# A gated graph network on one core: where the final adds, a layer norm's statistics and half of the candidate's state part stand in an item

## The chip, the cores and the metric

The kernel runs on one core of a Trainium2 chip. The metric is the device time of one execution in microseconds (us). The engines of the core are named as the profile names them: PE (matmul), PEld (its weight loads), DVE (vector), ACT (scalar), POOL (GpSimd), SP (the queue that issues all DMAs here).

## The reference

`x` is 32 graphs of 512 nodes with 256 features, `adj` the 32 adjacency matrices of 512 x 512. Each graph gets a layer norm with ReLU, then three layers of a gated recurrent unit whose input is the aggregate over neighbours, and the result is added to `x`.

```python
A = (adj != 0)
h = maximum(layernorm(x), 0)
for i in range(3):
    m = einsum('bnd,de->bne', h, weight[i])
    aggr = einsum('bst,bsd->btd', A, m)
    gi = aggr @ w_ih.T + b_ih
    gh = h @ w_hh.T + b_hh
    r = sigmoid(i_r + h_r)
    z = sigmoid(i_z + h_z)
    n = tanh(i_n + r * h_n)
    h = (1 - z) * n + z * h
return x + h
```

## The kernel before

Work goes by **items**. An item is one layer of one graph. Graphs are taken in 16 pairs `p`; the six items of a pair are q = 0 to 5, with layer `l = q // 2` and graph of the pair `m = q % 2`. So the two graphs alternate, and the state that item q makes is read by item q + 2. Pair 0 and pair 15 are written out, pairs 1 to 14 are a loop. There is no scheduler: each engine has its own list of instructions, written out in `item(p, q, first, last)` of that engine, and semaphores (`wait_ge`, `then_inc`) tie the lists together. The order of the calls in `item` is the order on the engine.

Each operand of a matmul is split into a high and a low half in f16 (`_hi` by ACT, `_lo` by POOL as the rest), and a product is three matmuls: hi x hi, lo x hi, hi x lo.

An item on **PE** is, in this order: the aggregate `agg_ps` (16 matmuls, lines 981 and 983); the first block product into `a_ps`; the candidate's state part, first half, into `hn_ps[0]` (`candidate`, lines 939 to 941); the fifth block product into `p_ps` (operands `t_hi`, `t_lo`; `block_product`, lines 956 to 960; it signals `m5_ready`); the candidate's state part, second half, into `hn_ps[1]`; the candidate's input part into `in_ps`; a block product into `b_ps` (`u2_ready`); the one into `a_ps` that ends the r gate of the first half of the nodes (`r1_ready`); the one into `p_ps` that ends it for the second half (`r2_ready`), which waits for DVE's shared sum; a third part into `b_ps` (`u3_ready`); the candidate's input part, second half, into a bank of `agg_ps`; and the last product into `b_ps` (operands `t_hi`, `wx_hi`; `z1_ready`), which waits for `z2_ready`.

The parts of the gates that meet in DVE's item: `t32_sum`, `low_agg`, `renew` of the item before (line 755, the new state), `t4_sum` (line 717), then in some items the final adds, the layer norm's statistics or a mask; then the **shared sum** `p_ps <- b_ps + m5_sb` (line 788, it waits for `u2_ready` and for ACT's copy of the fifth product `m5_copied`); then the sum into `z2_sb` (line 801, tiles `stage<-b_ps,stage`, after `u3_ready`); then `gate_n` (729), `pre_n` (736), `t1_sum` of the item that follows (702) and `weigh` (742, 747).

The **final adds** are `add_out(p - 1, m)`: line 685, two instructions, each adding one 128-column half of a graph's last state (`ln_y`, summed by POOL in `fin_sum`, line 457) to the input already in `x_out`. They run one pair late, in the items q = 1 (graph 0) and q = 2 (graph 1), and SP's `store` waits for them.

The **statistics** of a graph of the next pair are `ln_statistics` (line 656) ahead of the shared sum, `ln_mean_var` and `ln_eps` (660, 663) behind it, POOL's `rstd` (line 413) behind its last low half of the item, and DVE's `ln_offset` (666, 672) ahead of `t1_sum`. Before the change graph 0's stand in q = 2 and graph 1's in q = 3; ACT uses them in q = 3 and q = 4.

POOL's item: `t_low` (line 439) twice, `state_lo` of the item before (427, `hT_lo`), `t_low` again, `rstd`, `fin_sum` in q = 0 and 1, in q = 0 and 5 also `sum_h0` (421, `hT`), which `t1_sum` needs, and `t1_low` (433). ACT's item copies the fifth product with line 567 (`stage<-p_ps`) and then makes the high half of the new state (528).

## Time and profile before

| | |
|---|---|
| median of 3 runs | 1880.1 us (1866.57 to 1891.6) |
| profiled execution | 1882.45 us, its span 1880.5 us |
| PE busy | 1772.4 us (94%) |
| DVE busy | 1440.8 us (77%) |
| ACT busy | 1166.4 us (62%) |
| POOL busy | 1068.8 us (57%) |
| mean granted clock of PE | 0.976 |

The span is the time from the first to the last instruction of the profiled execution; 1.95 us of its time lie outside. "Granted clock" is the share of full speed that PE's clock was given; it is either full (2.4 GHz) or half (1.2 GHz), and a number between them is a mean over a stretch. A matmul's end in the trace is modelled, and successive matmuls overlap in it; distances between starts are what PE needs.

### The profile page before, as it was taken

The numbers are of one execution on the slowest core, as the hardware profiler recorded it, in microseconds if no ns is written. First come the engines' busy times: TensorE is split into PE (matmuls) and PEld (weight loads), VectorE is DVE, ScalarE is ACT, GpSimd is POOL, SyncE is SP. The second block draws the span as 40 slices with busy tenths as digits, with TensorE's granted clock in tenths as the row PEclk, the third lists the DMA queues.
The fourth block names the chain that finished last, engine by engine and source line by source line (L and its number), as shares of the span: only waits on it lengthen the run. The fifth ranks groups of instructions, "written<-read, shape, count | busy, mean of one in ns | idle before, by whom it ended". The sixth has DMA issues, their size and how long they took to land.

```text
span 1880.5 us, 32350 instructions
## 1 busy us (share of the span) xinstructions
PE 1772.4 (94%) x12007; PEld 1190.5 (63%) x12007; DVE 1440.8 (77%) x1919; ACT 1166.4 (62%) x2012; POOL 1068.8 (57%) x626
## 2 busy tenths in 40 slices
PE   8799999999899999999999999998999999999997
PEld 5566665666566666566666666665666665666665
DVE  6787878778587787878777778786787878777776
ACT  5676665765557666575665757655576565766655
POOL 3657465664556656566474655645556474665643
PEclk9999999999899999999999999998999999999999
DMA  4433333332333324232333242423424242332231
GB/s 140 99 71 92 78 67 101 73 95 67 67 103 73 95 72 107 56 88 80 93 86 88 60 109 67 100 67 57 112 68 101 67 95 72 78 89 67 46 79 45
DMA packets 337776, 153.57 MB, mean 82 GB/s; under 512 B 270656, under 2 KB 321088, under 8 KB 337728
## 3 DMA queue, kind: packets, MB, share of 16 engines
q1 hardware_dynamic: 337728, 152.88, 32.9%
q8 instruction: 36, 0.59, 0.1%
q14 instruction: 12, 0.10, 0.0%
HBM read 69.47 MB, written 16.78 MB: 46 GB/s over the span
## 4 chain that ended last, share of the span: by engine, by line
PE 67%; DVE 18%; issue 9%; ACT 5%; POOL 1%; DVEq 0%; DMA 0%; SPq 0%; POOLq 0%
PE agg_ps L981 6%; PE agg_ps L983 6%; DVE x_out L685 6%; PE b_ps L956 5%; PE b_ps L960 5%; PE b_ps L958 5%; PE p_ps L956 4%; PE p_ps L960 4%; PE p_ps L958 4%; PE hn_ps L940 3%; PE hn_ps L939 3%; PE hn_ps L941 3%; PE a_ps L956 3%; PE a_ps L958 3%; PE a_ps L960 3%
## 5 line engine op out<-in xcount | busy, mean ns | idle before, releaser
L439 POOL TENSOR_TENSOR t_lo<-t_sb,t_hi 128x512 f16<-128x512 f32 x288 | 437.1, 1532 | 315.7 <-ACT t_hi L538 315.7
L433 POOL TENSOR_TENSOR t_lo<-t_sb,t_hi 128x512 f16<-128x512 f32 x96 | 155.7, 1622 | 404.0 <-ACT t_hi L533 404.0
L981 PE MATMUL agg_ps<-mask,nat_hi 128*128 128x512 f16 x768 | 294.9, 384 | 13.1 <-issue 10.7
L983 PE MATMUL agg_ps<-mask,nat_lo 128*128 128x512 f16 x768 | 295.0, 384 | 0.0
L801 DVE TENSOR_TENSOR stage<-b_ps,stage 128x512 f32<-128x512 f32 x96 | 66.4, 691 | 296.3 <-PE b_ps L960 296.3
L427 POOL TENSOR_TENSOR hT_lo<-hT,hT_hi 128x1024 f16<-128x1024 f32 x95 | 232.8, 2450 | 15.2 <-ACT hT_hi L528 6.0
L538 ACT ACTIVATE t_hi<-t_sb 128x512 f16<-128x512 f32 x288 | 169.3, 619 | 81.7 <-DVE t_sb L711 81.5
L590 ACT ACTIVATE n_sb<-n_sb,bih_sb,gate_unscale 128x512 f32<-128x512 f32 x192 | 145.8, 806 | 79.5 <-DVE n_sb L736 79.5
L747 DVE TENSOR_TENSOR r_sb<-z_sb,r_sb 128x1024 f32<-128x1024 f32 x96 | 170.6, 1777 | 29.2 <-ACT z_sb L549 28.9
L956 PE MATMUL p_ps<-agg_hi,form_hi 128*128 128x256 f16 x384 | 111.7, 291 | 72.7 <-DVE p_ps L788 72.7
L755 DVE SCALAR_TENSOR_TENSOR hT<-n_sb,r_sb 128x1024 f32<-128x1024 f32 x96 | 178.4, 1858 | 0.0
L528 ACT ACTIVATE hT_hi<-hT 128x1024 f16<-128x1024 f32 x95 | 100.4, 1057 | 120.0 <-DVE hT L755 120.0
L543 ACT ACTIVATE r_sb<-p_ps,bsum,gate_unscale 128x256 f32<-128x256 f32 x192 | 97.8, 560 | 108.7 <-PE p_ps L960 108.7
L549 ACT ACTIVATE z_sb<-stage,bsum,gate_unscale 128x256 f32<-128x256 f32 x192 | 104.9, 593 | 95.3 <-DVE stage L801 95.3
L543 ACT ACTIVATE r_sb<-a_ps,bsum,gate_unscale 128x256 f32<-128x256 f32 x192 | 97.4, 557 | 99.7 <-PE a_ps L960 99.5
L939 PE MATMUL hn_ps<-hT_hi,wh_hi 128*128 128x512 f16 x384 | 145.8, 380 | 0.0
L940 PE MATMUL hn_ps<-hT_lo,wh_hi 128*128 128x512 f16 x384 | 145.8, 380 | 0.0
L941 PE MATMUL hn_ps<-hT_hi,wh_lo 128*128 128x512 f16 x384 | 145.7, 379 | 0.0
L729 DVE SCALAR_TENSOR_TENSOR n_sb<-hn_ps,bhn,r_sb 128x512 f32<-128x512 f32 x192 | 134.4, 742 | 2.7 <-ACT r_sb L543 2.7
L981 PEld LDWEIGHTS agg_ps<-mask,nat_hi 128*128 128x128 f16 x768 | 75.8, 99 | 94.7 <-issue 15.1
L742 DVE SCALAR_TENSOR_TENSOR r_sb<-n_sb,hT 128x1024 f32<-128x1024 f32 x96 | 117.7, 1226 | 23.6 <-ACT n_sb L590 20.1
L983 PEld LDWEIGHTS agg_ps<-mask,nat_lo 128*128 128x128 f16 x768 | 75.8, 99 | 85.9 <-issue 7.6
(150 smaller groups left out, 5229.7 us busy)
## 6 DMA issues: line engine op xcount, KB each, us to landing
adj_in<-adj SPq DMA_DIRECT2D x32, 1024.0 KB, 7.5
x_in<-x SPq DMA_DIRECT2D x32, 512.0 KB, 4.0
x_out<-x SPq DMA_DIRECT2D x32, 512.0 KB, 4.2
out<-x_out SPq DMA_DIRECT2D x32, 512.0 KB, 3.3
nat_hi<-hT_hi SPq DMA_TRANSPOSE x64, 3.1
nat_lo<-hT_lo SPq DMA_TRANSPOSE x64, 3.2
stage<-w_t SPq DMA_DIRECT2D x3, 256.0 KB, 4.8
stage<-wih_t SPq DMA_DIRECT2D x2, 384.0 KB, 4.4
```

The source lines that it names most:

```text
L427: pool.tensor_tensor(hT_lo[m][(l + 1) % 2][:, :, :], hT[m][:, :, :], hT_hi[m][(l + 1) % 2][:, :, :], ALU.subtract).then_inc(h_lo_ready, 1)
L439: pool.tensor_tensor(t_lo[:, k, :, :], t_sb[:, k, :, :], t_hi[:, k, :, :], ALU.subtract).then_inc(t_lo_ready, 1)
L543: act.activation(r_sb[:, j, t * HN:(t + 1) * HN], src[:, j, :], ACT.Sigmoid, bias=bsum[:, j:j + 1], scale=gate_unscale[:, 0:1]).then_inc(d ...
L755: dve.scalar_tensor_tensor(out=hT[m][:, :, :], in0=n_sb[:, :, :], scalar=H_SCALE, in1=dif_sb[:, :, :], op0=ALU.mult, op1=ALU.subtract).the ...
L939: pe.matmul(dst, w_hi[:, d, :], x_hi[:, d, :], start=d == 0, stop=False)
L940: pe.matmul(dst, w_hi[:, d, :], x_lo[:, d, :], start=False, stop=False)
L941: last = pe.matmul(dst, w_lo[:, d, :], x_hi[:, d, :], start=False, stop=d == DC - 1)
L956: pe.matmul(dst[:, c, :], w_hi[:, d, cols], x_hi[:, d, :], start=start and c == 0 and d == 0, stop=False, skip_group_check=True)
L958: pe.matmul(dst[:, c, :], w_hi[:, d, cols], x_lo[:, d, :], start=False, stop=False, skip_group_check=True)
L960: last = pe.matmul(dst[:, c, :], w_lo[:, d, cols], x_hi[:, d, :], start=False, stop=d == DC - 1, skip_group_check=True)
L981: pe.matmul(agg_ps[:, j, :], nat_hi[m][:, j, c, :], mask[m][:, c, :], start=c == 0, stop=False)
L983: mm = pe.matmul(agg_ps[:, j, :], nat_lo[m][:, j, c, :], mask[m][:, c, :], start=False, stop=c == SC - 1)
```

## The change

Four moves, with no instruction added or removed:

1. On DVE the final adds of q = 1 and q = 2 go from ahead of the shared sum to behind it (and behind `ln_mean_var` and `ln_eps` where these are).
2. The next pair's statistics of graph 0 go from q = 2 to q = 0 (in pair 0 to q = 1), on DVE and, with `rstd`, on POOL. Graph 1's stay in q = 3. `g` is now the graph that they belong to.
3. On PE both halves of the candidate's state part stand ahead of the fifth block product, in every item.
4. On SP the transposes of the state of the items 0 and 1 (`turn_h`) are issued ahead of the stores of the pair before.

```diff
@@ SP: pair
+                turn_h(p, 0)
                 if not first:
                     store(p - 1, 0)
-                turn_h(p, 0)
+                turn_h(p, 1)
                 if not first:
                     store(p - 1, 1)
-                turn_h(p, 1)
@@ POOL: item
                 t_low(p, q, 3)
-                if l == 1 and not last:
-                    rstd(p + 1, m)
+                if q in (1 if first else 0, 3) and not last:
+                    rstd(p + 1, q // 2)
@@ DVE: item
-                ahead = l == 1 and not last
+                ahead = q in (1 if first else 0, 3) and not last
+                g = q // 2
...
-                if q in (1, 2) and not first:
-                    add_out(p - 1, q - 1)
                 if ahead:
-                    dve.wait_ge(x_loaded[m], loads(p + 1))
-                    ln_statistics(m)
+                    dve.wait_ge(x_loaded[g], loads(p + 1))
+                    ln_statistics(g)
...
                 dve.tensor_tensor(p_ps[:, :, :], b_ps[:, :, :], m5_sb, ALU.add).then_inc(u4_ready, 1)
                 if ahead:
-                    ln_mean_var(m)
-                    dve.wait_ge(ln_aggr, SC * graphs(p + 1, m))
-                    ln_eps(m)
+                    ln_mean_var(g)
+                    dve.wait_ge(ln_aggr, SC * graphs(p + 1, g))
+                    ln_eps(g)
+                if q in (1, 2) and not first:
+                    add_out(p - 1, q - 1)
...
                 if ahead:
-                    ln_offset(p + 1, m)
+                    ln_offset(p + 1, g)
@@ PE: item
                 if not start:
+                    pe.wait_ge(gated, halves(*before(p, q), 1))
+                candidate(hn_ps[1][:, :], wh_hi[:, :, 2 * D + P:3 * D], wh_lo[:, :, 2 * D + P:3 * D], hh[:, :, :],
+                          hl[:, :, :]).then_inc(hn_ready, 1)
+                if not start:
                     pe.wait_ge(r2_sig, halves(*before(p, q), DC - 1))
...
                 block_product(p_ps, form_hi[:, l, 0, :, :], form_lo[:, l, 0, :, :], t_hi[:, 0, :, :],
                               t_lo[:, 0, :, :], start=True).then_inc(m5_ready, 1)
-                if not start:
-                    pe.wait_ge(gated, halves(*before(p, q), 1))
-                candidate(hn_ps[1][:, :], wh_hi[:, :, 2 * D + P:3 * D], wh_lo[:, :, 2 * D + P:3 * D], hh[:, :, :],
-                          hl[:, :, :]).then_inc(hn_ready, 1)
```

DVE, item q = 1 of the loop, before the change: from `t4_sum` (717) to the first gate operation (729). ISA and REGISTER_ALU rows only set up the value that a wait compares with.

```order
L717 SCALAR_TENSOR_TENSOR t_sb<-agg_ps,t_sb 128x512
L681 ISA
L682 ISA
L685 SCALAR_TENSOR_TENSOR x_out<-ln_y,x_out 128x4x128 x2
L786 REGISTER_ALU
L788 TENSOR_TENSOR p_ps<-b_ps,stage 128x512
L801 TENSOR_TENSOR stage<-b_ps,stage 128x512
```

The same place after the change (the lines behind the shared sum shift by one):

```order
L717 SCALAR_TENSOR_TENSOR t_sb<-agg_ps,t_sb 128x512
L785 REGISTER_ALU
L787 TENSOR_TENSOR p_ps<-b_ps,stage 128x512
L681 ISA
L682 ISA
L685 SCALAR_TENSOR_TENSOR x_out<-ln_y,x_out 128x4x128 x2
L802 TENSOR_TENSOR stage<-b_ps,stage 128x512
```

The two halves of the final add now stand between the shared sum and the sum into `z2_sb`, which was its neighbour.

POOL, item q = 0 of the loop, before the change: from the state's low half (427) to the low half of the next item's first operand (433).

```order
L427 TENSOR_TENSOR hT_lo_1<-hT,hT_hi_1 128x1024
L438 REGISTER_ALU
L439 TENSOR_TENSOR t_lo<-t_sb,t_hi 128x512
L456 REGISTER_ALU
L457 TENSOR_TENSOR ln_y<-fin_hi,fin_lo 128x1024
L420 ISA
L421 TENSOR_TENSOR hT<-hT_hi_0,hT_lo_0 128x1024
L433 TENSOR_TENSOR t_lo<-t_sb,t_hi 128x512
```

The same place after the change:

```order
L427 TENSOR_TENSOR hT_lo_1<-hT,hT_hi_1 128x1024
L438 REGISTER_ALU
L439 TENSOR_TENSOR t_lo<-t_sb,t_hi 128x512
L412 ISA
L413 TENSOR_TENSOR ln_rstd<-ln_ve,minus_half 128x4
L456 REGISTER_ALU
L457 TENSOR_TENSOR ln_y<-fin_hi,fin_lo 128x1024
L420 ISA
L421 TENSOR_TENSOR hT<-hT_hi_0,hT_lo_0 128x1024
L433 TENSOR_TENSOR t_lo<-t_sb,t_hi 128x512
```

The power operation of the statistics now stands ahead of the output sum (457) and the `hT` sum (421).

PE, item q = 1 of the loop, after the change: the end of the state part's first half, its second half, and the start of the fifth product (the lines on PE shift by one).

```order
L942 MATMUL hn_ps0<-hT_hi1_0,wh_lo 128x512
L940 MATMUL hn_ps1<-hT_hi1_0,wh_hi 128x512
L941 MATMUL hn_ps1<-hT_lo1_0,wh_hi 128x512
L942 MATMUL hn_ps1<-hT_hi1_0,wh_lo 128x512
...
L957 MATMUL p_ps<-t_hi,form_hi 128x256
L959 MATMUL p_ps<-t_lo,form_hi 128x256
```

Before the change the twelve `p_ps` matmuls stood ahead of the six of `hn_ps1`, directly behind `hn_ps0`.

## Rows read from the trace of the kernel before

**Rows 1.** Waits on PE, whole span: who waited for whom, us, times, longest.

```profile
PE p_ps L956 <- DVE p_ps L788: 72.7, 32, 3.8
```

**Rows 2.** Waits on PE, 0 to 140 us (the first pair).

```profile
PE p_ps L956 <- DVE p_ps L788: 7.3, 2, 3.8
PE p_ps L956 <- POOL t_lo L433: 6.9, 2, 4.7
```

**Rows 3.** Stretches: items q = 1, 2 of pairs 1 to 15: us, busy times, PEclk, DMA.

```profile
169.07:211.12 42.05, 37.57 (x249) 24.92 (x248) 33.55 (x43) 22.01 (x38) 23.38 (x14) 0.96 0.39 111
...
971.19:1013.24 42.05, 37.57 (x249) 24.94 (x248) 33.54 (x43) 22.02 (x38) 23.36 (x14) 0.96 0.38 107
...
sum 627.17, PE 561.76 PEld 372.56 DVE 501.39 ACT 330.23 POOL 347.97; mean PE 37.45 PEld 24.84 DVE 33.43 ACT 22.02 POOL 23.20
```

**Rows 4.** Stretches: the other four items, from pair 1 to pair 15.

```profile
1013.24:1084.46 71.22, 71.22 (x497) 48.53 (x496) 54.74 (x76) 49.52 (x86) 42.82 (x25) 1.00 0.31 69
1126.21:1197.42 71.21, 71.21 (x497) 48.53 (x496) 54.72 (x75) 49.52 (x86) 42.81 (x25) 1.00 0.31 70
1240.37:1321.12 80.75, 75.12 (x497) 49.22 (x496) 55.66 (x75) 50.04 (x86) 43.58 (x26) 0.93 0.29 60
...
sum 1016.53, PE 1005.87 PEld 681.08 DVE 769.36 ACT 694.86 POOL 601.14; mean PE 71.85 PEld 48.65 DVE 54.95 ACT 49.63 POOL 42.94
```

**Rows 5.** DVE in order of time, pair 8: start, duration, idle time before in brackets.

```profile
956.90 0.69 DVE L702 TENSOR_TENSOR t_sb<-hT 128x512 f32<-128x512 f32 x1 [0.31 <-POOL hT L421]
...
967.26 0.70 DVE L788 TENSOR_TENSOR p_ps<-b_ps,stage 128x512 f32<-128x512 f32 x1 [1.45 <-PE b_ps L960]
971.19 0.69 DVE L801 TENSOR_TENSOR stage<-b_ps,stage 128x512 f32<-128x512 f32 x1 [3.23 <-PE b_ps L960]
...
974.31 0.68 DVE L702 TENSOR_TENSOR t_sb<-hT 128x512 f32<-128x512 f32 x1
...
983.53 3.57 DVE L685 SCALAR_TENSOR_TENSOR x_out<-ln_y,x_out 128x512 f32<-128x512 f32 x2
987.03 0.68 DVE L788 TENSOR_TENSOR p_ps<-b_ps,stage 128x512 f32<-128x512 f32 x1
...
1006.45 1.39 DVE L656 BATCH_NORM_STATS2 ln_st<-x_in 128x6 f32<-128x256 f32 x4
```

**Rows 6.** DVE in order of time, 985.5 to 987.5 us: the second half alone.

```profile
984.49 2.61 DVE L685 SCALAR_TENSOR_TENSOR x_out<-ln_y,x_out 128x512 f32<-128x512 f32 x1
```

**Rows 7.** Line 685 over the span: shortest, median, longest duration of one in ns.

```profile
L685 DVE SCALAR_TENSOR_TENSOR x_out<-ln_y,x_out x62: 680/1047/2615, 181.4 to 1869.9; 128x512 f32<-128x512 f32 x62
```

**Rows 8.** POOL in order of time, pair 8.

```profile
966.38 2.12 POOL L427 TENSOR_TENSOR hT_lo<-hT,hT_hi 128x1024 f16<-128x1024 f32 x1 [0.15 <-ACT hT_hi L528]
968.46 1.16 POOL L439 TENSOR_TENSOR t_lo<-t_sb,t_hi 128x512 f16<-128x512 f32 x1
969.57 2.12 POOL L457 TENSOR_TENSOR ln_y<-fin_hi,fin_lo 128x1024 f32<-128x1024 f16 x1
971.65 2.13 POOL L421 TENSOR_TENSOR hT<-hT_hi,hT_lo 128x1024 f32<-128x1024 f16 x1
...
984.25 2.30 POOL L427 TENSOR_TENSOR hT_lo<-hT,hT_hi 128x1024 f16<-128x1024 f32 x1 [0.23 <-ACT hT_hi L528]
...
1009.29 1.02 POOL L413 TENSOR_TENSOR ln_rstd<-ln_ve,minus_half 128x4 f32<-128x4 f32 x1 [1.75 <-DVE ln_ve L663]
```

**Rows 9.** PE in order of time, item q = 0 of pair 8.

```profile
961.85 0.27 PE L956 MATMUL p_ps<-t_hi,form_hi 128*128 128x256 f16 x1
...
963.16 0.38 PE L939 MATMUL hn_ps<-hT_hi,wh_hi 128*128 128x512 f16 x1
...
964.45 0.38 PE L939 MATMUL in_ps<-agg_hi,wx_hi 128*128 128x512 f16 x1
...
972.28 0.27 PE L956 MATMUL b_ps<-t_hi,wx_hi 128*128 128x256 f16 x1
```

**Rows 10.** ACT in order of time, the same item.

```profile
963.36 0.60 ACT L567 ACTIVATE stage<-p_ps 128x512 f32<-128x512 f32 x1
965.24 1.06 ACT L528 ACTIVATE hT_hi<-hT 128x1024 f16<-128x1024 f32 x1 [1.29 <-DVE hT L755]
```

More of the change, by code:

```diff
@@ L784, in item @@
                 if ahead:
-                    dve.wait_ge(ln_stats, SC * graphs(p + 1, m))
+                    dve.wait_ge(ln_stats, SC * graphs(p + 1, g))
                 dve.wait_ge(u2_ready, items(p, q))
```

## The prediction

> **What bounds the kernel now.** I read four views, each to answer one question.
>
> First, the list of waits on PE, to see whether the matmul engine has any idle time to give back. One line holds nearly all of it: the first `p_ps<-agg` matmul (the product that ends the r gate, line 956) waits for DVE's shared sum `p_ps<-b_ps,stage` (line 788): 72.7 us in 32 waits [rows 1]. Over the first pair alone that line has 2 waits and 7.3 us [rows 2], so 30 waits and 65.4 us lie in the pairs 1 to 15: two a pair.
>
> Second, a table by stretches, to see in which items. I cut the span at the starts of the sum `stage<-b_ps,stage` (line 801, one an item) into the two items q = 1, 2 of each pair and the other four. The four (q = 3, 4, 5 and the next pair's q = 0) take 71.21 to 71.22 us with PE busy all of it at granted clock 1.00 [rows 4]: 71.21 / 4 = 17.80 us an item is what PE's own matmuls need, and nothing else bounds those items. The two items q = 1, 2 take 42.05 us instead of 35.61, and PE is idle for 42.05 - 37.57 = 4.48 us of that at a mean clock of 0.96 [rows 3].
>
> Third, DVE in order of time, for the cause. In q = 0 the shared sum starts at 967.26 after 1.45 us of idle time, when PE has delivered [rows 5]; one regular item later it should start at 967.26 + 17.80 = 985.06. In q = 1 it starts at 987.03, because the final adds (line 685, 3.57 us for both halves) stand ahead of it; in q = 2 the adds and the layer-norm statistics (1.39 us) both do [rows 5].
>
> Fourth, the clock: in the q = 1, 2 stretches it is 0.96 on average where the four other items run at 1.00 [rows 3, 4]. So part of the loss is PE at its lower level (1.2 GHz of 2.4) after it had stood idle, and that part goes if the idle time goes.
>
> **The sum to be gained.** The 15 stretches of q = 1, 2 sum to 627.17 us [rows 3]; 15 x 2 x 17.80 = 534.1; so 93.1 us lie above PE's own need. 65.4 us of it are the waits counted above, 27.7 us are left for the slower clock (for the pair shown, 0.04 x 42.05 = 1.7 us, and some pairs have more). The change can bring no more than this in these items: PE has no idle time in a 17.80 us item.
>
> **Part 1: final adds behind the shared sum.** The shared sum of q = 1 then starts at 985.06, when PE has delivered, and the r product need not wait. What is late next is the sum `stage<-b_ps,stage` (line 801), now right behind the adds on DVE; PE needs its result for its last product. Before, DVE is idle 3.23 us ahead of it [rows 5]; the adds took 3.57 us. But their length is not their own: the halves range from 0.68 to 2.61 us [rows 7]. The half that began at 984.49 ended at 987.10 [rows 6], and POOL's `hT_lo` subtraction ran from 984.25 to 986.55 [rows 8]: the add ended 0.55 us behind POOL. I read this as turns: a half waits until the POOL operation that runs ends, then takes 0.55 us itself. In the new place, in q = 1: the shared sum 985.06 to 985.76; POOL's `hT_lo` from 984.25 for 2.12 us (its length without the adds beside it [rows 8]), to 986.37; first half done 986.92; POOL's `t_lo` 1.16 us, to 988.08; second half done 988.63. The line-801 sum is due at 971.19 + 17.80 = 988.99. It starts on time with 0.36 us to spare. Behind it there is a second cover: the sum ends at 971.19 + 0.69 = 971.88 and PE starts the product that needs it at 972.28 [rows 5, 9], 0.40 us later, without a wait. q = 2 has the same neighbours. Cost taken: 0. Bounds: not below 0, since those items would be at 17.80; above, both halves at the longest, 2 x 2.61 = 5.22 us, would end at 990.98, 1.99 late, 1.59 after the 0.40 of cover, in 30 items 48 us. I take 0 because the turn-taking fits the row to the end; the remaining gate work of an item still has the 1.45 us of idle time at the next shared sum to catch up.
>
> A rule of the Trainium skill speaks against this place: "SBUF — State Buffer", section "Who interferes with whom", says that a DVE instruction with two SBUF inputs and a GpSimd instruction that reads SBUF exclude each other for a whole instruction, and the later one waits. Both halves and all three POOL operations there are of that kind. Rows 6 and 8 agree with it. By the rule alone the halves end as above if each waits for one operation, and 2.12 us later if POOL's next sum also gets in between: 990.75, an estimate that would cost 1.36 us an item.
>
> **Part 2: statistics of the next pair's first graph go from q = 2 to q = 0** (in pair 0 to q = 1). On DVE 1.39 us plus the small operations stand ahead of q = 0's shared sum, where 1.45 us are idle [rows 5]. The same statistics for the second graph stand in q = 3 already, and q = 3 lies in the 71.21 us stretches without loss [rows 4]: cost 0. On POOL the power operation that belongs to it (1.02 us) now stands ahead of the output sum and the `hT` sum: the latter ends at 971.65 + 2.13 + 1.02 = 974.80 instead of 973.78 [rows 8]. Queued behind it: DVE's `t_sb<-hT` sum, which before started at 974.31 without a wait [rows 5], thus about 0.5 us late, and then ACT's and POOL's halves of that operand. At the end of q = 5 the same sum waits 0.31 us for the same POOL operation today [rows 5], in a stretch that loses nothing [rows 4]. 0.5 us is also less than the 1.45 us of idle time ahead of the next shared sum. It does push POOL's `hT_lo` of q = 1: the second half then ends about 989.13, 0.14 late, inside the 0.40. Cost 0; if all of the 0.5 us came through in 15 pairs, 8 us.
>
> **Part 3: the second candidate half ahead of the fifth product.** PE issues the same matmuls; the fifth product ends one candidate half later, 964.45 - 963.16 = 1.29 us [rows 9]. Its result is copied by ACT from 963.36, 0.20 us after its end, for 0.60 us [rows 10]; now from 964.65 to 965.25. ACT's next operation, the high half of the new state, started at 965.24 after 1.29 us of idle time [rows 10]. So the copy takes exactly the idle place; 0.01 us. Its reader on DVE, the shared sum, comes 2 us later. In exchange the product's inputs (POOL's low half) get 1.29 us more time: in the first pair PE waits 6.9 us for them twice [rows 2], of which up to 2 x 1.29 = 2.6 us go.
>
> **Part 4: the SP queue.** The transposes of item 0's and 1's state move ahead of the stores of the last pair's output. A store waits for the adds, which now end near 988.6 instead of 987.10; the state's low half is ready at 986.4. Left behind the store, the transposes would go 2 us later; moved, they go when the state is there, earlier than before. Stores have nobody waiting but the next load into the same buffer. Cost 0.
>
> **First pair.** Its q = 1 now has the statistics, 1.39 us, ahead of a shared sum that already comes late; against that stand up to 2.6 us from part 3. Between -2.6 and +3 us with a clock fall; taken as 0.
>
> **Forecast.** The profiled execution took 1882.45 us (span 1880.5); 1882.45 - 93.1 = 1789.3. The median of the runs is 2.35 us below the profiled one: 1787 us.
>
> **Rivals.**
> *The adds outlast their cover.* Each half is held by POOL as long as the longest one seen. 48 us come back: 1835 us; in one of the two items alone, 1811. For it: POOL runs three operations on end there. Against it: the turn count leaves 0.36 + 0.40 us.
> *The POOL chain of q = 0.* The 0.5 us come through and add to the adds' lateness: 8 to 15 us, so 1795 to 1802.
> *The change does not do what it says:* the shared sum is held by something else once the adds are gone, the copy on ACT for instance, and the 65.4 us stay: 1880. Against: in q = 0 it starts as soon as PE delivers [rows 5].
> *Slower: the delayed copy of the fifth product, in all 95 items.* If the copy did not fit ACT's idle place, the state's high half, its low half on POOL, the transposes and the item that needs them would each be late. At the full 1.29 us an item it costs 95 x 1.29 = 123 us: 1910. It decides from 93.1 / 95 = 0.98 us an item on; with the first rival on top, 1958. Against it: the 1.29 us of idle time in rows 10.
>
> **How the numbers follow.** Forecast 0.77; adds outlast 0.11; POOL chain 0.06; no effect 0.03; slower 0.03. A difference of about 2% is what a measurement of this kernel can tell from none: below 1842.5 is faster, above 1917.7 slower. Faster: the first three cases, 0.94; same: no effect and half of the slow case, 0.045; slower: 0.015. The range starts at 1768: two of the fourteen four-item stretches are 9.2 to 9.5 us long (80.75 [rows 4]) for a reason that the change does not touch; the sum 1016.53 - 14 x 71.21 holds 19.6 us of it, and a run without it would end there. It ends at 1812, which takes in the POOL chain and the adds late in one of the two items.
>
> **What would show it.** Right: nearly no PE wait for line 788's sum after pair 0, the two-item stretches at 35.6 us with clock 1.00, a line-801 sum in q = 1, 2 that starts within 0.4 us of its place in other items, and no PE wait for it; ACT's copy directly ahead of the state's high half. Wrong: PE waits for line 801's sum (802 in the new file) in 30 items, or halves of the adds over 2 us; DVE waits over 0.6 us for `hT`; a PE wait for the transposes.

## The result, and the profile after

The changed kernel takes 1774.19 us, the median of 4 runs (1772.62 to 1774.68). Measured beside it, the kernel before took 1880.12 us (4 runs, 1866.57 to 1891.6). The ratio is 0.9438, with a 95% interval of 0.9375 to 0.9501: faster by 5.6%, and inside the predicted range (1768 to 1812), 13 us below the predicted 1787.

The profiled execution took 1774.18 us, its span 1772.4 us, with a mean granted clock of 0.994. The page of the profile after the change, its lines on busy time, on the instruction queues and on the chain that ended last:

```profile
PE 1739.3 (98%) x12007; PEld 1181.6 (67%) x12007; DVE 1415.2 (80%) x1919; ACT 1171.9 (66%) x2012; POOL 1065.2 (60%) x626
...
q8 instruction: 18, 0.29, 0.1%
...
PE 95%; DVE 2%; ACT 1%; issue 1%; POOL 1%; DMA 0%; SPq 0%; DVEq 0%; POOLq 0%
```

PE is now busy for 98% of the span, and 95% of the chain that ended last is PE itself. The waits on PE over the whole span, in the columns of [rows 1]:

```profile
PE p_ps L957 <- DVE p_ps L787: 8.0, 2, 4.5
PE hn_ps L934 <- DVE hT L755: 5.6, 1, 5.6
PE p_ps L957 <- POOL t_lo L433: 4.9, 2, 4.0
PE in_ps L940 <- issue: 2.9, 2, 1.9
```

Where there were 32 waits for the shared sum and 72.7 us [rows 1], there are 2 and 8.0 us, and both lie in pair 0, as 2 did before [rows 2]. The 30 of the pairs 1 to 15 are gone, and no other wait has come in their place. The table by stretches, cut as in [rows 3] and [rows 4] at the starts of the line-802 sum (801 before); first the stretches of q = 1, 2, then those of the other four items:

```profile
1562.21:1597.82 35.61, 35.61 (x249) 24.27 (x248) 30.75 (x36) 22.18 (x38) 23.12 (x13) 1.00 0.35 103
...
sum 534.02, PE 534.02 PEld 364.01 DVE 460.28 ACT 332.63 POOL 345.93; mean PE 35.60 PEld 24.27 DVE 30.69 ACT 22.18 POOL 23.06
```

```profile
1597.82:1669.04 71.22, 71.22 (x497) 48.54 (x496) 54.52 (x74) 49.80 (x86) 42.84 (x25) 1.00 0.30 67
...
sum 997.06, PE 997.06 PEld 679.46 DVE 786.33 ACT 697.28 POOL 600.20; mean PE 71.22 PEld 48.53 DVE 56.17 ACT 49.81 POOL 42.87
```

Every item of the pairs 1 to 15 now takes 17.80 us with PE busy all of it at clock 1.00. The difference of the two profiled executions, 1882.45 - 1774.18 = 108.3 us, is then: 627.17 - 534.02 = 93.15 us in the stretches of q = 1, 2 [rows 3]; 1016.53 - 997.06 = 19.5 us in the other stretches, where two passes were 9.2 to 9.5 us longer before [rows 4] and none is now; less 3.9 us, by which pair 0 is longer (134.65 against 130.79 us, from PE's first aggregate of pair 0 to that of pair 1); less 0.6 us of set-up ahead of it (23.51 against 22.89 us).

The cause in DVE's order of time, items q = 0, 1 and 2 of a pair in the middle, to be laid beside [rows 5]:

```profile
915.84 1.39 DVE L656 BATCH_NORM_STATS2 ln_st<-x_in 128x6 f32<-128x256 f32 x4
917.44 0.70 DVE L787 TENSOR_TENSOR p_ps<-b_ps,stage 128x512 f32<-128x512 f32 x1 [0.21 <-PE b_ps L961]
...
921.30 0.69 DVE L802 TENSOR_TENSOR stage<-b_ps,stage 128x512 f32<-128x512 f32 x1 [2.66 <-PE b_ps L961]
...
925.05 0.69 DVE L702 TENSOR_TENSOR t_sb<-hT 128x512 f32<-128x512 f32 x1
...
935.17 0.70 DVE L787 TENSOR_TENSOR p_ps<-b_ps,stage 128x512 f32<-128x512 f32 x1 [1.28 <-PE b_ps L961]
935.78 3.00 DVE L685 SCALAR_TENSOR_TENSOR x_out<-ln_y,x_out 128x512 f32<-128x512 f32 x2
939.10 0.69 DVE L802 TENSOR_TENSOR stage<-b_ps,stage 128x512 f32<-128x512 f32 x1 [0.32 <-PE b_ps L961]
...
952.97 0.70 DVE L787 TENSOR_TENSOR p_ps<-b_ps,stage 128x512 f32<-128x512 f32 x1 [1.44 <-PE b_ps L961]
953.58 2.76 DVE L685 SCALAR_TENSOR_TENSOR x_out<-ln_y,x_out 128x512 f32<-128x512 f32 x2
956.90 0.69 DVE L802 TENSOR_TENSOR stage<-b_ps,stage 128x512 f32<-128x512 f32 x1 [0.56 <-PE b_ps L961]
```

In q = 0 DVE makes the statistics and still stands idle for 0.21 us before PE delivers what the shared sum needs. In q = 1 the shared sum starts as soon as PE delivers (DVE has waited 1.28 us for it, in q = 2 1.44), the adds follow, and DVE is idle for 0.32 us before PE delivers what the next sum needs; in q = 2 it is 0.56 us. The line-802 sums stand 17.80 us apart: 921.30, 939.10, 956.90.

SP's queue in the item q = 1 of the same pair, in order of time:

```profile
934.49 1.24 SPq L332 DMA_TRANSPOSE nat_hi<-hT_hi  x1
936.70 1.23 SPq L332 DMA_TRANSPOSE nat_lo<-hT_lo  x1
938.81 0.39 SPq L313 DMA_DIRECT2D out<-x_out  x1
```

The transposes go when ACT's and POOL's halves of the state are there, and the store goes when the second half of the adds has ended, 935.78 + 3.00 = 938.78.

### The profile page after: what moved, and what is told of

Same layout as the page of the kernel before. It is cut to its first block, busy times and chain, and to the rows that moved or that the text cites. A ratio compares the mean times of both kernels' runs of the same rounds, so it can differ in the third digit from the quotient of the medians.

```text
span 1772.4 us, 32350 instructions
## 1 busy us (share of the span) xinstructions
PE 1739.3 (98%) x12007; PEld 1181.6 (67%) x12007; DVE 1415.2 (80%) x1919; ACT 1171.9 (66%) x2012; POOL 1065.2 (60%) x626
## 4 chain that ended last, share of the span: by engine, by line
PE 95%; DVE 2%; ACT 1%; issue 1%; POOL 1%; DMA 0%; SPq 0%; DVEq 0%; POOLq 0%
PE agg_ps L984 9%; PE agg_ps L982 9%; PE b_ps L957 7%; PE b_ps L959 7%; PE b_ps L961 7%; PE p_ps L957 5%; PE p_ps L961 5%; PE p_ps L959 5%; PE a_ps L957 5%; PE a_ps L961 5%; PE a_ps L959 5%; PE hn_ps L942 5%; PE hn_ps L941 5%; PE hn_ps L940 5%; PE in_ps L940 2%; PE in_ps L942 2%
## 5 line engine op out<-in xcount | busy, mean ns | idle before, releaser
L982 PE MATMUL agg_ps<-mask,nat_hi 128*128 128x512 f16 x768 | 291.1, 379 | 2.0 <-POOL nat_lo L451 2.0
L984 PE MATMUL agg_ps<-mask,nat_lo 128*128 128x512 f16 x768 | 291.1, 379 | 0.0
L427 POOL TENSOR_TENSOR hT_lo<-hT,hT_hi 128x1024 f16<-128x1024 f32 x95 | 226.0, 2379 | 15.3 <-ACT hT_hi L528 7.7
L567 ACT ACTIVATE stage<-p_ps 128x512 f32<-128x512 f32 x96 | 57.4, 598 | 113.7 <-PE p_ps L961 113.7
L722 DVE SCALAR_TENSOR_TENSOR agg_lo<-agg_ps,agg_hi 128x512 f16<-128x512 f32 x192 | 123.0, 682 | 0.0
```

The source lines that it names most:

```text
L427: pool.tensor_tensor(hT_lo[m][(l + 1) % 2][:, :, :], hT[m][:, :, :], hT_hi[m][(l + 1) % 2][:, :, :], ALU.subtract).then_inc(h_lo_ready, 1)
L982: pe.matmul(agg_ps[:, j, :], nat_hi[m][:, j, c, :], mask[m][:, c, :], start=c == 0, stop=False)
L984: mm = pe.matmul(agg_ps[:, j, :], nat_lo[m][:, j, c, :], mask[m][:, c, :], start=False, stop=c == SC - 1)
```

## The experiments

Two questions were put to the chip. The first is which of the four moves bring the 106 us: the theory is that moves 1 and 4 do, together; the rival is that the statistics or the candidate's half have a share. The second is why the two long stretches of the four other items (a pass is one round of the loop over pairs) are gone, which the prediction had left to the low end of its range: the candidate's new order could have ended them, or they come by chance.

**1. The adds and the queue alone.** The kernel before, with moves 1 and 4: the adds behind the shared sum, the transposes ahead of the stores. Statistics and candidate stay.

```diff
@@ before, SP: pair
+                turn_h(p, 0)
                 if not first:
                     store(p - 1, 0)
-                turn_h(p, 0)
+                turn_h(p, 1)
                 if not first:
                     store(p - 1, 1)
-                turn_h(p, 1)
@@ before, DVE: item
-                if q in (1, 2) and not first:
-                    add_out(p - 1, q - 1)
...
                     ln_eps(m)
+                if q in (1, 2) and not first:
+                    add_out(p - 1, q - 1)
```

> The kernel before with two of the four moves: the final adds behind the shared sum, and the transposes ahead of the stores. Statistics in q = 2 and 3 and the candidate's halves stay as before. Theory (the two moves are the gain, the others only tidy): q = 1 takes 17.80 us; in q = 2 the statistics' small operations (0.6 us) push the adds, the line-801 sum is some 0.6 us late, 0.2 us after its cover of 0.40: 18.0 us. Pair 0 as before, 3.9 us shorter than in the changed kernel. Time 1770 to 1776 us. Rival (the statistics in q = 2 hold the shared sum on their own, as the extra 3.2 us of q = 2 over q = 1 in the kernel before suggest): 15 x 3.2 = 48 us more, 1820 us. Rival (the candidate's order is needed in the steady items): waits for the low half of t_sb in every item, over 1800 us.

Measured: 1777.09 us (4 runs: 1771.56, 1791.69, 1773.59, 1780.6), ratio 0.9491 (0.9426 to 0.9557). In the profiled run (1771.56) all items of the pairs 1 to 15 take 17.80 us and pair 0 takes 132.21. These two moves are the whole gain in the items q = 1 and 2. The 0.2 us by which q = 2 was expected to stay late did not come: its adds took 2.24 us there, and DVE was idle for 0.50 us ahead of the next sum. Two of the runs are 9 and 20 us longer than the shortest, which no run of the changed kernel was; that is followed up in 6 to 9. Move 4 alone was not run; the list of PE's waits before the change holds none for a transpose that it moves.

**2. The candidate's half alone.** The kernel before, with move 3.

```diff
@@ before, PE: item
                           hl[:, :, :]).then_inc(hn_ready, 1)
                 if not start:
+                    pe.wait_ge(gated, halves(*before(p, q), 1))
+                candidate(hn_ps[1][:, :], wh_hi[:, :, 2 * D + P:3 * D], wh_lo[:, :, 2 * D + P:3 * D], hh[:, :, :],
+                          hl[:, :, :]).then_inc(hn_ready, 1)
...
                               t_lo[:, 0, :, :], start=True).then_inc(m5_ready, 1)
-                if not start:
-                    pe.wait_ge(gated, halves(*before(p, q), 1))
-                candidate(hn_ps[1][:, :], wh_hi[:, :, 2 * D + P:3 * D], wh_lo[:, :, 2 * D + P:3 * D], hh[:, :, :],
-                          hl[:, :, :]).then_inc(hn_ready, 1)
```

> The kernel before with one move: both candidate halves ahead of the fifth product. Theory (this order has no part in the gain): the 30 waits for the shared sum stay, 65 us; the steady items stay at 17.80, 19.4 and 22.7 us; pair 0 within 3 us of before. Time 1860 to 1883 us, within 1% of the kernel before. Rival (a part of the gain comes from here): below 1845 us.

Measured: 1867.23 us (10 runs, 1863.93 to 1869.29), ratio 0.9935 (0.9912 to 0.9959). PE's waits for the shared sum are what they were:

```profile
PE p_ps L956 <- DVE p_ps L788: 73.0, 32, 3.9
```

So the candidate's half has no part in the 93 us. It is still 12 us below the kernel before, whose 19 runs beside it have a median of 1879.26 us and reach from 1865.6 to 1887.0: the low end is where this one always is.

**3. The queue undone.** The changed kernel with the stores ahead of the transposes again.

```diff
@@ after, SP: pair
-                turn_h(p, 0)
                 if not first:
                     store(p - 1, 0)
-                turn_h(p, 1)
+                turn_h(p, 0)
                 if not first:
                     store(p - 1, 1)
+                turn_h(p, 1)
```

> The changed kernel with the stores ahead of the transposes again. Theory (the adds now end at 938.8 us in pair 7 of the changed kernel, the store goes then, the transposes 0.4 and 2.2 us behind it, and the second lands 3.2 us later at 944.2, while PE starts the item that needs it at 941.5): a PE wait of about 2.7 us in q = 2 and 2.5 us in q = 3 of 15 pairs, 78 us, and with falls of the clock up to 25 us more: 1850 to 1880 us, that is, the gain is lost. Rival (transposes have time enough; the move is cosmetic): 1774 us.

Measured: 1881.28 us (10 runs, 1874.31 to 1888.83), ratio 1.0023 (0.9993 to 1.0052). The whole gain is lost. DVE, POOL and SP's queue in one item q = 2 of this kernel, each in its order of time:

```profile
1004.42 2.64 DVE L685 SCALAR_TENSOR_TENSOR x_out<-ln_y,x_out 128x512 f32<-128x512 f32 x2
1002.83 2.13 POOL L427 TENSOR_TENSOR hT_lo<-hT,hT_hi 128x1024 f16<-128x1024 f32 x1 [0.78 <-ACT hT_hi L528]
1007.09 0.39 SPq L313 DMA_DIRECT2D out<-x_out  x1
1007.52 1.76 SPq L332 DMA_TRANSPOSE nat_hi<-hT_hi  x1
1009.32 1.49 SPq L332 DMA_TRANSPOSE nat_lo<-hT_lo  x1
```

Its waits on PE, and one of them in PE's order of time:

```profile
PE agg_ps L982 <- DMA nat_lo<-hT_lo: 87.5, 30, 4.0
```

```profile
1012.88 0.39 PE L982 MATMUL agg_ps<-mask,nat_hi 128*128 128x512 f16 x1 [2.57 <-DMA nat_lo<-hT_lo]
```

The adds of that item end at 1004.42 + 2.64 = 1007.06; the store goes at 1007.09, and only then the transposes that stand behind it, though the state's low half, the later of the two, was there at 1002.83 + 2.13 = 1004.96. The next item's aggregate, which reads them, then waits: 30 times, 87.5 us in all. Moving the adds without the queue changes one loss for another of nearly the same size: before, 65.4 us of waits and 27.7 us of slower clock in the pairs 1 to 15, here 87.5 us of waits. In the profiled run, the shortest of the ten, the slower clock adds little (mean granted clock 0.991); in the others the mean is 0.982 to 0.988.

**4. The statistics undone.** The changed kernel with graph 0's statistics in q = 2 again, for pair 0 as for the others.

```diff
@@ after, DVE: item (and POOL's rstd likewise)
-                ahead = q in (1 if first else 0, 3) and not last
-                g = q // 2
+                ahead = l == 1 and not last
+                g = m
```

> The changed kernel with graph 0's statistics in q = 2 again (and in pair 0 too), all else as changed. Theory (in q = 2 they push the adds behind them by 0.6 us and POOL's power operation comes between the two halves; the line-802 sum is 0.6 us late, 0.2 us of it through to PE): 1771 to 1778 us. Rival (the statistics ahead of the shared sum hold PE on their own): 1.5 us or more in each of 15 pairs with falls of the clock, 1800 us and more.

Measured: 1772.7 us (4 runs, 1772.24 to 1773.56), ratio 0.9441 (0.9392 to 0.949). All items take 17.80 us. Move 2 changes nothing that can be measured, in either direction: the shared sum of q = 2 has room for the statistics once the adds are behind it. The 0.2 us that were expected to come through to PE did not: DVE is still idle for 0.49 us ahead of the line-802 sum of q = 2.

**5. More work behind the adds.** The changed kernel with six more small statistics operations (of 0.33 us, 2.07 us together) behind the adds of q = 1 and q = 2; their results go into a buffer of their own, `spare`, that nothing reads. This measures the cover on which part 1 of the prediction rests.

```diff
@@ after, DVE: item
                 if q in (1, 2) and not first:
                     add_out(p - 1, q - 1)
+                    for i in range(6):
+                        dve.bn_stats(spare[:, 6 * (q - 1) + i, :], whh_sb[:, 0, 0:256])
```

> The changed kernel with six more statistics operations of 0.33 us each, on data of their own, behind the final adds in q = 1 and q = 2 (2.07 us; nothing reads them). Theory (the line-802 sum has 0.32 and 0.56 us of idle time ahead of it there, and 0.40 us of cover behind it): 2.07 - 0.72 = 1.35 us of PE waiting in q = 1 and 1.1 us in q = 2, 15 x 2.45 = 37 us: 1811 us, up to 1830 with falls of the clock. Rival (DVE's later work takes it up, or the cover is much larger): below 1790 us. Rival (the delay is carried into the item that follows and grows): above 1840 us.

Measured: 1812.02 us (4 runs, 1810.48 to 1819.23), ratio 0.9694 (0.966 to 0.9729). The first of PE's waits in this kernel (line 805 is the sum that was 802):

```profile
PE b_ps L960 <- DVE stage L805: 32.2, 30, 1.1
```

Each of the 30 waits is 32.2 / 30 = 1.07 us. The items, from PE's first aggregate to that of the next, are 17.80 + 1.22 us (q = 1) and 17.80 + 1.30 us (q = 2) long, with the granted clock at 1.00: the row counts a wait from the modelled end of the matmul before, which runs 0.38 us where the next one starts after 0.22 in an unbroken row, so about 0.16 us of each wait are not in it. By the items' lengths 2.07 - 1.22 = 0.85 us of the added work lay in cover in q = 1 and 0.77 in q = 2, where the adds now took 3.08 us instead of 2.76. That is the point from which the rival "the adds outlast their cover" decides: the prediction's 0.36 + 0.40 = 0.76 us.

**6. The candidate undone.** The changed kernel with move 3 taken back: the reverse of the diff in 2.

> The changed kernel with the candidate's second half behind the fifth product again, in all items. Theory A (the order matters to nothing but pair 0): median within 4 us of the changed kernel, runs within 5 us of each other. Theory B (with the old order some passes of PE's loop begin with a halt of 9 to 10 us while PE's code is fetched again, as in two of the 14 passes of the kernel before, and with the new order none): median 3 to 15 us above the changed kernel, runs spread over 10 to 20 us, the lowest near 1771 us; the profile may or may not show one.

Measured: 1773.9 us (6 runs: 1782.16, 1772.44, 1775.05, 1772.75, 1790.89, 1772.06), ratio 0.9497 (0.946 to 0.9534). The median and the shortest run are as the changed kernel's (1774.19 and 1772.62), as theory A has it; two runs are longer than the shortest by 10 and by 19 us, as theory B has it. The profiled one (1782.16) is such a run. In its order of time on PE, the first matmul behind the loop's branch from pair 10 to pair 11:

```profile
1230.57 0.58 PE L982 MATMUL agg_ps<-mask,nat_hi 128*128 128x512 f16 x1 [3.55 <-issue]
```

The branch at the end of PE's loop, as shortest, median and longest duration in ns over the 14 passes, first in this kernel, then in the changed kernel, then in the kernel before:

```profile
L1080 PEldq COMPARE_BRANCH  x14: 76/208/4776, 264.0 to 1660.1; - x14
```

```profile
L1080 PEldq COMPARE_BRANCH  x14: 76/208/238, 263.5 to 1652.1; - x14
```

```profile
L1079 PEldq COMPARE_BRANCH  x14: 76/208/5098, 265.4 to 1757.0; - x14
```

And the queue q8, which brings instructions, on the pages of experiment 6 and of the kernel before, where the changed kernel has 18 packets:

```profile
q8 instruction: 27, 0.44, 0.1%
```

```profile
q8 instruction: 36, 0.59, 0.1%
```

So the long passes are halts of PE at its own loop branch: one branch of 4.8 us and 9 packets more in experiment 6, two long passes and 18 packets more in the kernel before. The trace's records of q8 show when they come. In the changed kernel there are 12 packets up to 247 us, in pair 0 and the loop's first pass, 6 from 1653 us on, behind the loop's last branch at 1652.1, and none in between. In experiment 6 the 9 more begin at 1226.2 us, with the branch, and come one after the other until 1323.6, through that whole pass: the body was brought once more. Then PE runs on at the lower clock for a while. By stretches around the halt of experiment 6:

```profile
1215.00:1226.50 11.50, 11.50 (x89) 8.48 (x87) 8.27 (x11) 7.35 (x12) 10.12 (x6) 1.00 0.24 47
1226.50:1231.00 4.50, 0.95 (x7) 0.40 (x6) 3.77 (x5) 3.06 (x5) 2.84 (x2) 0.86 0.60 78
1231.00:1236.00 5.00, 3.52 (x9) 1.09 (x8) 0.96 (x1) 0.18 (x1) 0.00 (x0) 0.50 0.55 41
```

The Trainium skill, "Runtime: NRT & Kernel Launch", section "Instruction fetch mechanics", says that a taken branch whose target is not held forces a fetch of it before execution goes on. The 9 packets with the 4.8 us branch agree with that; the other passes, with branches of 0.21 us and no packets, show that the body is usually still held.

**7. The kernel before, once more.** Not changed, profiled once more, to see if its two halts belong to it.

> The kernel before, profiled once more. Theory A (the two long passes belong to the kernel): two stretches of 80.5 us again, at pairs 3 to 4 and 10 to 11, span near 1880 us. Theory B (they come by chance, differently in each execution): another number of them or other pairs, and a span that goes with it: 1862 us with none, 9.4 us more for each.

Measured: 1869.14 us, with 18 packets and no halt; pair 0 takes 133.17 us. Its span of 1867.2 us is 5 us longer than was expected without halts. Against the profiled run of [rows 4] it is 13.3 us shorter: the items q = 0 of the two pairs that had begun with a halt by 18.1 us, while pair 0 is 2.4 us longer and the items q = 2 and 3 together are 2.3. The halts come in some executions and not in others. So the kernel before can do without them as well, and its runs of 1865.6 to 1893.6 us differ by more than the 20 us that its two halts cost in the profiled one.

**8. The new order in the last item only,** and **9. in the first item only.** The changed kernel, with both halves of the candidate ahead of the fifth product only in q = 5, or only in q = 0.

```diff
@@ after, PE: item
-                if not start:
-                    pe.wait_ge(gated, halves(*before(p, q), 1))
-                candidate(hn_ps[1][:, :], wh_hi[:, :, 2 * D + P:3 * D], wh_lo[:, :, 2 * D + P:3 * D], hh[:, :, :],
-                          hl[:, :, :]).then_inc(hn_ready, 1)
+                if (q == ITEMS - 1):
+                    if not start:
+                        pe.wait_ge(gated, halves(*before(p, q), 1))
...
                               t_lo[:, 0, :, :], start=True).then_inc(m5_ready, 1)
+                if not (q == ITEMS - 1):
+                    if not start:
+                        pe.wait_ge(gated, halves(*before(p, q), 1))
...
```

In experiment 9 the condition is `(q == 0)`.

> The changed kernel with the new order of the candidate's halves only in q = 5, the last item of PE's loop body, and the old order in the five others. The halts of 9 to 10 us at the loop's branch came in 4 of 10 timed runs of the two kernels with the adds moved and the old order, and in none of 13 timed runs of the three with the new order throughout. Theory A (the item ahead of the branch decides): runs within 5 us of each other, median 1771 to 1775 us. Theory B (the item behind the branch, or the body as a whole, decides): one run or more lies 8 to 20 us above the lowest.

> The changed kernel with the new order only in q = 0, the first item of PE's loop body, and the old order in the five others. Theory B1 (the item behind the branch decides, where PE waits for the operand of the fifth product): runs within 5 us of each other, median 1771 to 1775 us. Theory A or B2 (the item ahead of the branch, or the body as a whole): one run or more lies 8 to 20 us above the lowest.

Measured: experiment 8, 1773.8 us (7 runs, of which one at 1782.49, the rest 1772.46 to 1774.9), ratio 0.9421 (0.9375 to 0.9468); its profile is the long run and has one halt and 27 packets. Experiment 9, 1791.46 us (6 runs: 1808.67, 1789.77, 1799.97, 1789.5, 1792.94, 1789.97), ratio 0.952 (0.9471 to 0.957); all six runs are long, and the profiled one, the longest, has four halts. From experiment 9's page and its waits on PE:

```profile
q8 instruction: 54, 0.88, 0.2%
```

```profile
PE agg_ps L982 <- issue: 22.4, 8, 3.8
```

54 - 18 = 36 packets are 4 x 9, as the four halts. So the order in one item does not keep the halts away, neither next to the branch nor next to its target; with the new order in the first item alone all six runs were long, where with the old order throughout two of six were (experiment 6). The theories that put the cause into one of these places fell with this.

**10. The first pair as before.** The changed kernel, with moves 2 and 3 left out in pair 0 only.

```diff
@@ after, DVE: item (and POOL's rstd likewise)
-                ahead = q in (1 if first else 0, 3) and not last
-                g = q // 2
+                ahead = q in (2 if first else 0, 3) and not last
+                g = q % 2 if first else q // 2
@@ after, PE: item; the second candidate half
+                if not first:
+                    if not start:
+                        pe.wait_ge(gated, halves(*before(p, q), 1))
...
                               t_lo[:, 0, :, :], start=True).then_inc(m5_ready, 1)
+                if first:
+                    if not start:
+                        pe.wait_ge(gated, halves(*before(p, q), 1))
...
```

> The changed kernel, but pair 0 in the order of before (the candidate's second half behind the fifth product, the statistics in q = 2). Theory (pair 0 lost 3.9 us to the change, 134.65 against 130.79 us, by the new order's wait ahead of the input part and a longer fall of the clock): 1769 to 1772 us. Rival (pair 0 varies from run to run by as much): 1772 to 1776 us.

Measured: 1772.85 us (5 runs, 1769.64 to 1773.39), ratio 0.947 (0.9443 to 0.9496); pair 0 takes 133.87 us in the profile. The run alone decides nothing. Over all profiles, pair 0 in the old order took 130.79 and 133.17 us (the kernel before), 132.21 (experiment 1) and 133.87 (here), and as changed 134.65 (the changed kernel), 134.78 (3) and 134.76 (5).

## Why the prediction was right, point by point

**The bound and the sum.** Right, and nearly to the tenth: 93.1 us were said to lie above PE's need in the stretches of q = 1, 2, and 93.15 came. Both its parts went, the 65.4 us of waits and the 27.7 us of slower clock (0.96 before [rows 3], 1.00 now). A side remark of it is misread: the pair shown does not lose 1.7 us to the clock, with others losing more, but 37.57 - 35.61 = 1.96 us, and the mean is 27.7 / 15 = 1.85. Experiment 1 shows that the adds and the queue bring it, and 2 that the candidate's half does not.

**Part 1.** Right in its steps. Shared sum to the end of the adds was worked out as 988.63 - 985.06 = 3.57 us; measured 938.78 - 935.17 = 3.61. The spare time ahead of the next sum was 0.36; measured 0.32. POOL in order of time beside the adds:

```profile
934.54 2.13 POOL L427 TENSOR_TENSOR hT_lo<-hT,hT_hi 128x1024 f16<-128x1024 f32 x1 [0.23 <-ACT hT_hi L528]
936.62 1.61 POOL L439 TENSOR_TENSOR t_lo<-t_sb,t_hi 128x512 f16<-128x512 f32 x1
938.19 2.58 POOL L457 TENSOR_TENSOR ln_y<-fin_hi,fin_lo 128x1024 f32<-128x1024 f16 x1
```

And the two halves of the adds alone:

```profile
935.78 1.44 DVE L685 SCALAR_TENSOR_TENSOR x_out<-ln_y,x_out 128x512 f32<-128x512 f32 x1
937.14 1.64 DVE L685 SCALAR_TENSOR_TENSOR x_out<-ln_y,x_out 128x512 f32<-128x512 f32 x1
```

The turns are as they were read from [rows 6] and [rows 8]: the first half ends at 935.78 + 1.44 = 937.22, which is 0.55 us behind the end of `hT_lo`, 934.54 + 2.13 = 936.67, and the second at 938.78, which is 0.55 us behind the end of `t_lo`, 936.62 + 1.61 = 938.23. POOL waits for its turn too. For `t_lo` the prediction had this in its times (it starts behind the first half and ends 988.08 - 986.37 = 1.71 us behind `hT_lo`; measured 938.23 - 936.67 = 1.56). For the output sum it had not: that takes 2.58 us instead of the 2.12 of [rows 8]. The rule of the Trainium skill ("SBUF — State Buffer", section "Who interferes with whom": the pair of ports that both engines share is an exclusive lock) agrees with this; its harder reading, by which POOL's output sum would have got in between and the add had ended 2.12 us later, did not happen. Over the span the longest half is 1.64 us instead of the 2.61 of [rows 7], while the median is longer, 1.46 instead of 1.05:

```profile
L685 DVE SCALAR_TENSOR_TENSOR x_out<-ln_y,x_out x62: 682/1456/1643, 188.0 to 1761.8; 128x512 f32<-128x512 f32 x62
```

**The rival "the adds outlast their cover".** It did not occur, and its point of decision was placed about right: experiment 5 found 0.85 and 0.77 us of cover. That its 1812.02 us are near the 1811 that the prediction gives for adds late in one of the two items is chance: there 15 items are 1.59 us late on 1787 us, here 30 items 1.26 us on 1774. The rival's longest halves of 2.61 us were those of the old place; in the new one the longest is 1.64.

**Part 2.** Cost 0, right, and experiment 4 shows it. Worked out was that `t_sb<-hT` in q = 0 starts about 0.5 us later. Before, it started 974.31 - 967.26 = 7.05 us behind the shared sum [rows 5], now 925.05 - 917.44 = 7.61: 0.56 later, and it costs nothing, as said. The rival of the POOL chain (8 to 15 us) did not occur.

**Part 3.** Cost 0, right. ACT in order of time, q = 0, beside [rows 10]:

```profile
914.76 0.60 ACT L567 ACTIVATE stage<-p_ps 128x512 f32<-128x512 f32 x1 [1.24 <-PE p_ps L961]
915.35 1.06 ACT L528 ACTIVATE hT_hi<-hT 128x1024 f16<-128x1024 f32 x1
```

The copy has taken the idle place directly ahead of the state's high half. The slower rival (1910 us) did not occur. What the prediction did not have is the effect of this order on the halts, below.

**Part 4.** Its cost was rightly 0, but the prediction put no price on leaving it out. It said that the transposes would go 2 us later if they were left behind the store, and did not follow that to PE. Experiment 3 did: the second transpose goes 1009.32 - 1004.96 = 4.4 us behind its half of the state, which makes 87.5 us of waits, and with them the whole gain is lost.

**First pair.** Taken as 0, with -2.6 to +3 us; the two profiled executions differ by +3.9, outside of that. PE's waits for `t_lo` fell from 6.9 to 4.9 us, inside the 2.6 that were allowed, those for the shared sum rose from 7.3 to 8.0, and 2.9 us of a new wait ahead of `in_ps` came, which experiment 2 has too (2.6 us). The kernel before itself differs by 2.4 us between two executions. Over all profiles pair 0 took 130.79 to 133.87 us in the old order and 134.65 to 134.78 as changed (experiment 10), so a part of the 3.9 us probably belongs to the change; how much stays open.

**The 13 us by which it was off.** The term is the two long passes of [rows 4], which the forecast kept and of which the range's low end (1768) said that the change does not touch them. They went: +19.5 us, less the 3.9 us of pair 0 and 0.6 of set-up. That is 15.1 us on the profiled execution; of these the forecast's 2.35 us, by which the median was put below the profiled execution, go off again, since the two are now equal. The mechanism of the prediction did not foresee this part; only its range allowed for it. Experiments 6 to 9 show what they are (halts at PE's loop branch, with 9 packets each) and that they come by chance in the kernel before. Whether the change has a part in their absence is not settled. With the new order in every item and the other moves, none of 13 runs was long (the changed kernel, experiments 4 and 10: 1769.64 to 1774.68). With the old order in some or all items of the loop, 2 of 4 (experiment 1), 2 of 6 (6), 1 of 7 (8) and 6 of 6 (9) were. Only the profiled runs show halts; the others are counted by their time. In experiment 2 the new order alone takes the spread of the kernel before from 21.4 to 5.4 us. That speaks for a part of the order, but by which mechanism is open: PE executes the same number of instructions in either order, and neither of the two places tried explains it. Against it: one run of experiment 5 is long too (1819.23), with the new order throughout, and was not profiled. The ten runs of experiment 3, also in the new order, are 14.5 us apart, and their clocks are too, so they tell nothing here. Experiments 1 to 4, 8 and 9 ran on one chip, 5, 6, 7 and 10 on another; new and old order were compared on both (0 of 4 against 2 of 4 long runs in experiments 4 and 1, 0 of 5 against 2 of 6 in 10 and 6).

## What to carry to other kernels

When work that a store waits for is moved later, look at what stands behind that store on its DMA queue: here the order of the stores and the transposes on SP decided between 106 us of gain and none. When an engine that does nothing urgent shares time with one that does, place its work between two due times and count the room to the tenth: 0.76 us of cover was worked out and about 0.8 was found. And when a loop's passes differ for no reason in its data flow, look at the branch and at the instruction queue's packets before the difference is put down to an edit, and take more than one profile.

## What the runs showed of the hardware

A loop's body on PE of 746 matmuls, 249 + 497 of the stretches, was usually run 14 times with 18 instruction packets in all, and branches of 0.21 us. In some passes the branch took 4.7 to 5.1 us with 9 more packets, and the first item of the pass became 7.5 to 9.3 us longer: PE stood idle twice, in experiment 6 for 3.55 and 1.48 us, and ran at 1.2 GHz for a while behind it. How often it came differed between kernels with the same matmuls in another order: by their times in all six runs of experiment 9, in none of the changed kernel's.

The clock did not fall behind every pause of PE. In the kernel before, PE's 30 pauses in the pairs 1 to 15 are of two lengths. The 16 of 1.44 to 1.45 us (all those of q = 1, and q = 2 of pair 15) were not followed by a fall. Of the 14 of 2.86 to 3.05 us (q = 2), 12 were, which is how the mean came to 0.96 [rows 3]; the two that were not stand in the two pairs that began with a halt. Three stretches of 6 us that begin with the first matmul behind a pause, of 1.44 us, of 3.04 with a fall, and of 3.04 without; the clock is the number behind the last bracket:

```profile
987.77:993.77 6.00, 6.00 (x46) 4.51 (x47) 3.17 (x6) 2.65 (x5) 2.42 (x2) 1.00 0.74 175
1008.79:1014.79 6.00, 6.00 (x35) 4.18 (x36) 1.93 (x8) 1.84 (x4) 1.02 (x1) 0.72 0.81 193
1358.72:1364.72 6.00, 6.00 (x46) 4.51 (x47) 3.56 (x11) 2.64 (x5) 1.02 (x1) 1.00 0.80 195
```

In the profiled run of experiment 3, 26 pauses of 2.5 to 3.2 us were followed by no fall, and the four of 3.6 to 4.0 us, in the pairs 1 and 15, were. In the 13 other pairs the two items are about 20.9 and 20.5 us long, 5.8 us above 2 x 17.80, which is the two pauses with no loss to the clock on top. A pause of 2.57 us there, and one of 4.04:

```profile
1012.88:1018.88 6.00, 6.00 (x34) 3.34 (x35) 3.79 (x5) 2.48 (x5) 1.29 (x1) 1.00 0.20 69
198.61:204.61 6.00, 6.00 (x24) 2.77 (x25) 0.92 (x2) 1.19 (x2) 0.00 (x0) 0.72 0.00 0
```

So the length of the pause alone does not decide at about 3 us: 2.86 us were followed by a fall in one kernel, 3.20 were not in the other. What makes the difference was not tried.
